# Softmax sums of 16-wide heads from ones in the values' padding, and key halves added on VectorE

**Profiler page.** How to read it: one execution, slowest core, us unless ns; L and a number is a source line. 1 busy time by engine, 2 the same in 40 slices (tenths; PEclk the granted TensorE clock), 3 DMA queues, 4 the chain that set the end, 5 groups by cost and what they waited for, 6 DMA issues and landing times.

```text
span 3714.5 us, 83714 instructions
## 1 busy us (share of the span) xinstructions
PE 3418.9 (92%) x35084; PEld 2512.5 (68%) x35084; DVE 1958.6 (53%) x3647; ACT 1674.8 (45%) x3338; POOL 947.1 (25%) x764
## 2 busy tenths in 40 slices
PE   7999999999999999999999999999999999989986
PEld 6776767666676766667676766766676676756654
DVE  5574555555645555564555656455555644343433
ACT  1244444445444444444444454444444444444442
POOL 6773032050503205050230505123050410000000
PEclk8999999999999999999999999999999999999998
DMA  6210101010110101011010101101010110100000
GB/s 218 63 48 24 29 21 44 16 38 13 33 32 19 44 13 44 13 33 32 19 41 16 38 18 33 32 19 38 19 33 24 33 32 10 32 4 7 1 7 4
DMA packets 114687, 115.13 MB, mean 31 GB/s; under 512 B 9232, under 2 KB 114192, under 8 KB 114192
## 3 DMA queue, kind: packets, MB, share of 16 engines
q1 hardware_dynamic: 114320, 109.78, 9.8%
HBM read 105.56 MB, written 4.19 MB: 30 GB/s over the span
## 4 chain that ended last, share of the span: by engine, by line
PE 71%; POOL 8%; DVE 8%; ACT 6%; issue 5%; DMA 1%; SPq 0%; DVEq 0%; POOLq 0%; ACTq 0%
PE banks L713 17%; PE banks L705 15%; PE banks L923 12%; PE banks L864 7%; PE banks L889 6%; DVE nmx L1223 5%; POOL work L1573 4%; POOL work L1583 4%; PE banks L828 3%; ACT work L1432 2%; PE banks L698 2%; PE banks L875 2%; PE banks L998 2%; PE banks L720 2%; PE banks L893 1%
## 5 line engine op out<-in xcount | busy, mean ns | idle before, releaser
L713 PE MATMUL banks<-work,weights 128*128 128x256 f32 x3584 | 868.1, 390 | 46.7 <-ACT work L1362 25.6
L1223 DVE TENSOR_REDUCE nmx<-banks 128x4 f32<-128x1024 f32 (+1 forms) x640 | 717.4, 1164 | 356.1 <-PE banks L864 354.7
L713 PEld LDWEIGHTS banks<-work,weights 128*128 128x128 f32 x3584 | 674.0, 194 | 186.7 <-issue 65.0
L1432 ACT ACTIVATE work<-banks 128x1024 f32<-128x1024 f32 (+1 forms) x640 | 598.2, 980 | 342.8 <-PE banks L893 341.8
L705 PE MATMUL banks<-weights,work 128*128 128x256 f32 x2688 | 654.6, 390 | 17.3 <-ACT work L1432 7.0
L705 PEld LDWEIGHTS banks<-weights,work 128*128 128x128 f32 x2688 | 503.3, 193 | 117.3 <-issue 41.6
L1611 POOL TENSOR_TENSOR work<-work,row 128x512 f32<-128x512 f32 x64 | 81.3, 1271 | 1584.4 <-PE banks L698 1584.4
L889 PE MATMUL banks<-work 32*128 32x256 f32 (+1 forms) x5120 | 398.3, 396 | 43.7 <-ACT work L1432 29.5
L864 PE MATMUL banks<-work 32*128 32x256 f32 (+1 forms) x5120 | 356.0, 391 | 65.5 <-DVE nmx L1223 27.3
L1583 POOL TENSOR_TENSOR work<-work 128x512 f32<-128x512 f32 x256 | 391.1, 1531 | 78.9 <-DVE work L1193 78.9
L1236 DVE TENSOR_TENSOR work<-banks,work 128x256 f32<-128x256 f32 x256 | 108.1, 422 | 473.0 <-ACT work L1442 471.1
(11 more groups left out here) (151 smaller groups left out, 3585.4 us busy)
## 6 DMA issues: line engine op xcount, KB each, us to landing
weights<-in_w_all SPq DMA_DIRECT2D x289, 256.0 KB, 2.7
work<-in_w_setup SPq DMA_DIRECT2D x41, 256.0 KB, 4.8
work<-in_ctx SPq DMA_DIRECT2D x32, 256.0 KB, 2.9
work<-in_x SPq DMA_DIRECT2D x16, 256.0 KB, 2.9
out<-work SPq DMA_DIRECT2D x16, 256.0 KB, 2.2
weights<-in_w_all SPq DMA_DIRECT2D x1, 3072.0 KB, 15.6
row<-in_rows SPq DMA_DIRECT2D x1, 1664.0 KB, 7.6
weights<-in_w_all SPq DMA_DIRECT2D x1, 1024.0 KB, 10.0
```

Of the source, the lines that this page charges most:

```text
L713: ins = e.matmul(b[:, m * 256:m * 256 + 256], wslot(w)[:, k, m * P:m * P + P], xin[:, k, :], start=(k == 0 and (m == 0 or closed)) if star ...
L1223: e.tensor_reduce(nmax(s, n)[:, 2 * p:2 * p + 2, :], b, AX, ALU.max, negate=True).then_inc(*freed("max", n, p, i))
L1432: e.activation(dst, src, ACT.Exp).then_inc(*freed("exp", n, p, i))
```

**Timings so far.**

| what | value |
|---|---|
| time, median of 3 | 3717.55 us (3712.91 to 3720.97) |
| time of the profiled execution | 3716.26 us |
| its span | 3714.5 us |
| its mean granted TensorE clock | 0.976 of full speed |
| PE busy | 3418.9 us, 92% |
| DVE busy | 1958.6 us, 53% |
| ACT busy | 1674.8 us, 45% |
| POOL busy | 947.1 us, 25% |
| DMA | 115.13 MB, mean 31 GB/s |

**Computes.**

```python
# L0_xattn: 16 heads of 16, keys from ctx_1024, window of +-64
scores = jnp.where(local, q @ k.T / 4, -inf);  ctx = softmax(scores) @ v
# L0_ffn: a cell of 6 nodes, each an attention of 8 heads of 32 without mask
o = _mha(q, k, v, Wq[c], Wk[c], Wv[c], Wo[c]);  nodes[c] = act_w[c] * o + q
# L1_xattn: 16 heads of 16, per-head layer norm of q and k, keys masked by mask_BxS2_bk0
p = softmax(where(padding_mask, q @ k.T / 4, -inf));  ctx = p @ v
```

**Patch.**

- Kinds x and y: the unused halves of the value slots hold 1.0 rather than 0.0, so one product gives the values in one half of each 32-row strip and the sums of the exponentials in the other. The products against `one_of` go. Each quad writes a bank of its own. ACT copies the even quad's two parts out (op `part`), DVE adds the odd quad's with two masked operations and swaps the 16-row halves of the sums by a stream shuffle (op `sums`). The last DVE multiply reads SBUF.
- Kind c: DVE adds the two key halves of the exponentials (op `add`, 128x1024 out), and the sums take one product round rather than two.
- POOL fills the last attention's value slots (op `fill`) ahead of its `y_v`.
- To make room for `added` in SBUF, the ring has four slots rather than five, and `y_v` and `y_o` are streamed rather than resident.
- The scheduler has other durations, another seed, other weights of its random part, and 0.5 rather than 0.8 for a change of PE's tiling.

```diff
-STREAMED = W_LOADED[:18]
-RING = 5
+STREAMED = W_LOADED[:20]
+RING = 4
+SWAP = [(lane + DH) % 32 for lane in range(32)]
...
-        s = st_done[n] = do("PE", "st", n, 1.12 if kind != "x" else 1.6, nm, *((st_done[n - 1],) if par == 1 else ()),
+        s = st_done[n] = do("PE", "st", n, 1.12 if kind != "x" else 1.6, nm, 
                             *(("PE", "fold", (k, c)) for k in "qkv" for c in (4, 5)), ("PE", "cb", 4), ("PE", "cb", 5),
-                            takes=("score", "score" if par == 1 else "kept", "half") + (("open",) if par == 0 else ()))
+                            takes=("score", "kept", "half"))
         e = [do("ACT", "exp", (n, p), 0.91 if kind != "x" else 0.7, s, frees=((s, p),)) for p in range(2)]
-        pv = do("PE", "pv", n, 1.75 if kind != "x" else 1.6, *e, v, *((("PE", "pv", n - 1),) if par == 1 else ()),
+        both = (do("DVE", "add", n, 1.2, *e),) if kind == "c" else ()
+        pv = do("PE", "pv", n, 1.3 if kind == "c" else 0.9, *e, *both, v,
                 frees=((s, 2),))
         if par == 0:
+            part[n] = do("ACT", "part", n, 0.7, pv, frees=((s, "rest"),))
             return pv
...
+        if par == 1:
+            sums = do("DVE", "sums", n, 1.35, pv, part[n - 1], frees=((s, "rest"),))
+            r = do("ACT", "norm", n, 0.75, sums, kept)
+            return do("DVE", "norm", n, 0.34, r)
...
-    rng = np.random.default_rng(400381)
-    lean = [0.3 * v for v in rng.random(len(steps))]
-    tail = [t * (1 + 0.0 * v) for t, v in zip(tail, rng.random(len(steps)))]
+    rng = np.random.default_rng(720053)
+    lean = [0.0 * v for v in rng.random(len(steps))]
+    tail = [t * (1 + 0.3 * v) for t, v in zip(tail, rng.random(len(steps)))]
...
-                    for what in range(2):
-                        for kc in range(NC):
-                            for g in range(4):
-                                left = (v[:, kc, 128 * f + 32 * g:128 * f + 32 * g + 32] if what == 0
-                                        else one_of[:, par, :] if par is not None else ones[:, 0:32])
...
+                    for kc in range(NC):
+                        for g in range(4):
+                            left, right = v[:, kc, 128 * f + 32 * g:128 * f + 32 * g + 32], pt(half, g)[:, 0, :]
...
+                    if kind == "c":
+                        for g in range(4):
+                            ins = e.matmul(b[32 * g:32 * g + 32, S:2 * S], ones[:, 0:32], added[:, half, g, :],
+                                           start=False, stop=True, tile_position=(0, 32 * g))
...
+                elif op == "add":
...
+                    e.tensor_tensor(added[:, half], pt(half, 0, 4)[:, :, 0:S], pt(half, 0, 4)[:, :, S:2 * S], ALU.add).then_inc(
+                        *tell(vec[s], "added", a, i))
...
+                elif op == "sums":
+                    e.wait_ge(*when("pv mm", a, i))
+                    e.wait_ge(*when("norm", a - 1, i))
+                    odd, total, out = at("norm", a, i)[:, 0:S], pair_sums(s, a), ctx_out(s, a)
+                    e.scalar_tensor_tensor(total, odd, em[:, 0:1], total, ALU.mult, ALU.add).then_inc(
+                        *tell(vec[s], "sums", a, i))
+                    e.scalar_tensor_tensor(out, odd, em[:, 1:2], out, ALU.mult, ALU.add).then_inc(
                         *freed("norm", a, i))
+                    e.wait_ge(*when("sums", a, i))
+                    e.stream_shuffle(total, total, SWAP).then_inc(*tell(vec[s], "swapped", a, i))
...
+                elif op == "part":
+                    e.wait_ge(*when("pv mm", a, i))
+                    even = at("norm", a, i)[:, 0:S]
+                    e.activation(pair_sums(s, a), even, ACT.Copy, scale=em[:, 1:2])
+                    e.activation(ctx_out(s, a), even, ACT.Copy, scale=em[:, 0:1]).then_inc(*freed("norm", a, i))
```

More of the change, by code:

```diff
@@ L45 @@
 W_LOADED = (["a_q", "a_k", "a_v", "a_o"] + [f"fc{j}" for j in range(4)] + [f"proj{j}" for j in range(4)]
-            + ["x_q", "x_k", "x_v", "x_o", "r_q", "r_v"]
+            + ["x_q", "x_k", "x_v", "x_o", "r_q", "r_v", "y_v", "y_o"]
             + [f"{n}{c}" for c in range(NODES) for n in ("eq", "co")]
-            + ["y_q", "y_k", "y_v", "y_o"])
-STREAMED = W_LOADED[:18]
-RING = 5
-W_GROUPS = {"c": (18, 30), "y": (30, 34)}
+            + ["y_q", "y_k"])
+STREAMED = W_LOADED[:20]
+RING = 4
+W_GROUPS = {"c": (20, 32), "y": (32, 34)}
 W_COMPUTED = [f"{n}{c}" for c in range(NODES) for n in ("cq", "ck", "cv")] + ["fourier"]
-WSLOT = {n: RING + i for i, n in enumerate(W_LOADED[18:] + W_COMPUTED)}
+WSLOT = {n: RING + i for i, n in enumerate(W_LOADED[20:] + W_COMPUTED)}
 USED_BY = {("a_qkv", 0): ("a_q",), ("a_qkv", 1): ("a_k",), ("a_qkv", 2): ("a_v",), ("a_o", 0): ("a_o",),
            ("fc", 0): ("fc0", "fc1"), ("fc", 1): ("fc2", "fc3"), ("down", 0): ("proj0", "proj1"), ("down", 1): ("proj2", "proj3"),
-           ("x_q", 0): ("x_q",), ("x_k", 0): ("x_k",), ("x_v", 0): ("x_v",), ("x_o", 0): ("x_o",), ("ob", 0): ("x_o",),
+           ("x_q", 0): ("x_q",), ("x_k", 0): ("x_k",), ("x_v", 0): ("x_v",), ("x_o", 0): ("x_o",), ("ob", 0): ("x_o", "y_o"), ("y_v", 0): ("y_v",), ("y_o", 0): ("y_o",),
            ("r_qv", 0): ("r_q",), ("r_qv", 1): ("r_v",)}
@@ L134, in setup_steps @@
     folded("nb", 0, 10.4, "DVE", 0.7, *scale, *cb)
-    folded("ob", 0, 3.8, "DVE", 0.8, w["y"])
+    folded("ob", 0, 3.8, "DVE", 0.8)
     folded("n5", 0, 1.2, "DVE", 0.4, scale[5], cb[5])
@@ L203, in entry_steps @@
     xb = do("POOL", "x+x_bo", 0, 1.25, x_t, ("DVE", "ob", 0))
-    st_done, nm_done = {}, {}
+    st_done, nm_done, part = {}, {}, {}
     def heads(n, q, k, v):
@@ L214, in heads @@
         nm = do("ACT", "nm", n, 0.28, b, frees=((b, 0),))
-        s = st_done[n] = do("PE", "st", n, 1.12 if kind != "x" else 1.6, nm, *((st_done[n - 1],) if par == 1 else ()),
+        s = st_done[n] = do("PE", "st", n, 1.12 if kind != "x" else 1.6, nm,
                             *(("PE", "fold", (k, c)) for k in "qkv" for c in (4, 5)), ("PE", "cb", 4), ("PE", "cb", 5),
-                            takes=("score", "score" if par == 1 else "kept", "half") + (("open",) if par == 0 else ()))
+                            takes=("score", "kept", "half"))
         e = [do("ACT", "exp", (n, p), 0.91 if kind != "x" else 0.7, s, frees=((s, p),)) for p in range(2)]
-        pv = do("PE", "pv", n, 1.75 if kind != "x" else 1.6, *e, v, *((("PE", "pv", n - 1),) if par == 1 else ()),
+        both = (do("DVE", "add", n, 1.2, *e),) if kind == "c" else ()
+        pv = do("PE", "pv", n, 1.3 if kind == "c" else 0.9, *e, *both, v,
                 frees=((s, 2),))
         if par == 0:
+            part[n] = do("ACT", "part", n, 0.7, pv, frees=((s, "rest"),))
             return pv
[L223 to L226, removed]
+        if par == 1:
+            sums = do("DVE", "sums", n, 1.35, pv, part[n - 1], frees=((s, "rest"),))
+            r = do("ACT", "norm", n, 0.75, sums, kept)
+            return do("DVE", "norm", n, 0.34, r)
         r = do("ACT", "norm", n, 0.75, pv, kept)
-        return do("DVE", "norm", n, 0.34, r, frees=opened)
+        return do("DVE", "norm", n, 0.34, r, frees=((s, "rest"),))
     done = [heads(n, x_q, x_k, x_v) for n in range(4)]
@@ L300, in entry_steps @@
     y_q = do("DVE", "y_qn", 0, 0.65, y_q)
-    y_v = through("y_v", 0, 1.75, "ACT", 0.6, out[1])
+    filled = do("POOL", "fill", 0, 1.1, ("PE", "rpv", 1))
+    y_v = through("y_v", 0, 1.75, "ACT", 0.6, out[1], also=(filled,))
     y_q = through("y_q_t", 0, 0.44, "ACT", 1.8, y_q, ("PE", "y_v", 0))
@@ L405, in program_plan @@
             for i, t, n in sorted(waiting[e], key=lambda w: (
-                    ((2.5 if e == "SP" else 1.5) if w[0] < 0 else w[0]) + (0 if kept_mode(w[2]) else 0.8) + lean[w[2]], w[1], w[2])):
+                    ((2.5 if e == "SP" else 1.5) if w[0] < 0 else w[0]) + (0 if kept_mode(w[2]) else 0.5) + lean[w[2]], w[1], w[2])):
                 if not idle[e]:
@@ L460 @@
     scalar_tensor_tensor = tensor_reduce = reciprocal = tensor_copy = bn_stats = bn_aggr = memset = _self
-    affine_select = dma_start = wait_ge = then_inc = drain = _self
+    affine_select = dma_start = stream_shuffle = wait_ge = then_inc = drain = _self
 class Signal:
@@ L496, in build @@
         ones_bf = sb("ones_bf", [P, P], BF16)
-        one_of = sb("one_of", [P, 2, 32])
         ewb = sb("ewb", [P, 3 * NODES])
@@ L513, in build @@
         unit = pair + [pair[b // 2][:, b % 2, :] for b in range(BANKS)]
+        added = sb("added", [P, HALVES, 4, S])
         small = [dict(
@@ L636, in ctx_out, with pair_sums @@
             return slot(s, CTX)[:, f, :]
+        def pair_sums(s, n):
+            return slot(s, XT)[:, quad(n)[2], :]
         def mix_views(s, p):
@@ L763, in tensor @@
                 elif op == "ob":
-                    arrived("x_o")
-                    once("weights", "y")
+                    arrived("x_o", "y_o")
                     once("vectors")
@@ L904, in tensor @@
```

(92 more changed lines are left out.)

**Estimate beforehand.** TensorE, busy 92% of the span, was taken as the bound. 3717.6 us less 192 us of its work, plus 35 us (20 for the ends, 15 for idle time in the middle), gave about 3560 us, between 3510 and 3615.

**After the run.** Run time went down by 2.3%.

The changed kernel takes 3626.48 us (median of 4, 3623.88 to 3629.49) against 3715.23 us for the kernel before (median of 4 in all, 3703.01 to 3720.97): a ratio of 0.9766, 95% interval 0.9739 to 0.9792. It is faster by 89 us, and by a little over half of what was forecast.

A forecast was written before the change was run, and what follows sets the result against it.

The forecast's parts named there:

- 192 us of its work go: TensorE's value products lose rounds: 5.4 us an entry in kind c, 3.6 in y, about 3.0 in x; 16 entries.
- 15 us for more idle time in the middle: In the long middle, TensorE operations find data late behind additions in DVE's in-order queue: 15 us off the gain.
- 20 us for the ends: First 100 us and last 300 us have less other work to fill in, so no gain there: 20 us off.
- VectorE's load alone: DVE rises from 1959 to about 2275 us, some 64% of the new span, and doesn't become the bound.
- the addition's time (1.2 us): On DVE, 192 additions estimated at 1.2 us each from a 128x1024 reduction of about 1.18 us: 230 us.
- The link from exponentials over addition to value product: In kind c an addition now stands between exponentials and `pv`, so more TensorE operations find their data late.
- streaming two more weights through four slots: Weight loads: two more weights streamed, four slots rather than five, should cost nearly nothing.
- The slower side: No other TensorE work ready: 192 kind c quads each expose about 1.35 us, 259 us, about 3785 us; chance slower 0.04.

The follow-up runs named there:

- the 16-wide part alone: Changed kernel with kind c's additions undone (two rounds of ones again), the scheduler's old duration for that step and another seed: 3702.52 us, ratio 0.9987 to the kernel before.

**Why the prediction was half right.**

It said 3560 us, between 3510 and 3615; the kernel took 3626 us.

**TensorE is the bound, and 192 us of its work go: right, within 6 us.** The value products became 186 us shorter in the trace: 87 in the cell (forecast 86), 58 in the last attention (58), 41 in the first (48: a round took 0.32 us there, not the 0.375 reckoned).

**Where the fall in time came from: 186 us less of value products, less 22 us by which TensorE's other operations became dearer, less 75 us of new idle time, is 89 us.** The 22 us go with a lower granted clock, 0.969 of full speed on average rather than 0.976, most of it between 100 and 1000 us (0.96 rather than 0.98), where TensorE also has more idle time than before (88 rather than 54 us of 900). The prediction had no term for that.

**"15 us for more idle time in the middle" and 20 us for the ends: this is the step that failed.** Both terms together, 35 us, stand against 97 us, the 186 us of shorter products less the 89 us gained. The prediction priced the additions by VectorE's load alone (63% in the profile, 64% forecast, which was right) and judged that an engine with a third of its time free costs little. The price came by another way:

- The additions cost about 46 us. With the same order of instructions and additions of 4 columns rather than 256, the kernel's ratio to before was 0.9642 rather than 0.9766.
- About 27 of the 46 us, uncertain by some 10, come from the second SBUF operand. With a reduction of the same length that reads one operand in the addition's place, the ratio was 0.9692, and GpSimd's multiplies fell from 1601 and 1368 ns to 1533 and 1284 ns. An addition beside GpSimd's work took 1445 ns rather than 1222, and a GpSimd multiply beside an addition 2016 rather than 1524 ns. That it is the operand and not the addition's wide write shows in multiplies that write 512 columns to SBUF but read one operand from PSUM: they took 681 ns with and without GpSimd beside them. The prediction took the addition's time (1.2 us) from a reduction that reads PSUM, and such a reduction can't show this. (Its 1.18 us follows a mean over two shapes, 1164 ns; the one of 1024 columns takes 1.22 us, as does an addition with nothing of GpSimd beside it.) The mean of 1.33 us, 254 us in all and not 230, is the visible part; GpSimd's busy time, 59 us longer than with the small additions, is the larger one.
- The other 19 us or so, as uncertain, are what VectorE's time in its in-order queue costs; this part is what the reduction left over, and was not isolated further. The link from exponentials over addition to value product, which the prediction named as the danger, cost nothing: with the value product no longer waiting for the addition the ratio was 0.9764.
- Some 28 us more of delay against the kernel's own schedule (74 us, less the 46 of the additions) are there without the additions; a kernel with the 16-wide part alone had 39 us. The traces place about 15 of them in the first 100 us; in the trace with the small additions the kernel falls back by another 9 us more than before up to 400 us and by 14 us more from there to 2800 us. The prediction said that streaming two more weights through four slots should cost nearly nothing, and the start speaks against that. The scheduler puts the one-off product of `x_o` and `y_o` first (at 0 us, before at 41 us), and counts no time for its weights to arrive; TensorE's first operation is that product at 14.54 us, where before it began with an entry's transposes at 12.82 us. With a ring of four slots the fifth streamed load waits 10.6 us for that product to free one, and the loads of the next entries stand behind it in the same queue: they are issued from 18.74 us, before from 8.50 us. That this is the cause was read from the trace and not tried alone. With another seed for both kernels the difference at 100 us was some 9 us, so it depends on the order too.

**The end: the schedule itself.** Its own sum of TensorE's work fell by 210 us, its end by 163, so 47 us more of idle time were planned from the start. The rest of the shortfall is delay against the schedule, 74 us more than before, and 163 - 74 is the measured 89.

**The slower side** (each addition exposed on TensorE, 3785 us) didn't happen: the four entries in flight give TensorE other work while an addition runs, and taking the wait for it away changed nothing.

The main cause of the outcome is thus: 186 us less TensorE work made the kernel faster by 89 us, since the additions gave 46 us back, some 27 of them because they read two SBUF operands beside GpSimd's work, and other things the remaining 51: a tighter fixed order, a slower start and a lower clock. How these 51 us divide stays open.

The Trainium skill has the rule that bears on the 27 us: "SBUF — State Buffer", section "SBUF: two separate sides", says that a VectorE operation with two SBUF inputs and a GpSimd operation that reads SBUF exclude each other for a whole instruction. This trace agrees: a GpSimd multiply that began 0.21 us into an addition ended 1.37 us after it, 2.37 us long and not 1.51, and a subtraction of 8 columns lasted 1.51 us beside a multiply of 1.51 us.

**What to carry to other kernels.**

Work moved off a bound engine is priced by whom the new operation meets, not only by the load of the engine that takes it: look at whether it reads two SBUF operands while GpSimd has a long chain of its own. Where a kernel carries its own schedule, compare the trace's start times with the schedule's, stretch by stretch; a delay that grows at a steady rate and stops when one engine's work stops points at that engine, and a run has to confirm it, as here the small additions did (24 us of growth in the middle rather than 60). And where the order is drawn by a seed, compare a change at equal seeds too: here drawing the order anew moved either kernel by 47 to 56 us, and one draw left the 16-wide part alone with a gain of 0.13%.

**What the runs showed of the hardware.**

- Two engines that wait on no semaphore of each other still share something. Of 192 additions of 1024 columns on VectorE, the 103 with no GpSimd instruction beside them took 1222 ns on average (1190 to 1228), the 89 others up to 2322 ns; GpSimd's slower multiply of 512 columns took up to 2569 ns beside an addition (2016 on average, 40 of them) and 1524 ns without one (216).
- VectorE's reductions don't meet this: the 222 reductions of 512 columns from SBUF (those of one source line) that overlapped GpSimd's work in the changed kernel took 679 ns, and so did the 34 that didn't. Nor do multiplies with one operand in PSUM: those of 512 columns that write SBUF took 681 ns beside GpSimd's work (22) and 681 ns without (106), while multiplies of 256 columns with both operands in SBUF took 1094 ns (12) and 421 ns (52).
- Short operations suffer as well. The layer norm's scaling of 256 columns (one SBUF tensor in, one out) took 408 ns with no GpSimd instruction beside it (222 times) and 1420 ns with one (34 times). The Trainium skill, "SBUF — State Buffer", section "SBUF: two separate sides", counts an operation in a mode that uses two ports among those that take the shared pair; which mode this one ran in, no run here shows.
